# Graph network layer, 100,000 nodes, float32: relu written in place in PSUM, rounding of the hidden values on ScalarE, VectorE operations with one operand in PSUM

### Which function is being tuned?

```python
def mlp(h):
    return relu(h @ w1 + b1) @ w2 + b2
msgs = mlp(x[dst])                                  # x: (100000, 256) float32, 25000 edges
agg = segment_sum(msgs, src, num_segments=100000)
out = layernorm(x + mlp(x + agg), axis=-1)          # no scale, no shift, eps 1e-5
```

### What was edited?

In the node stage relu writes back into the PSUM tile that it reads, instead of to the SBUF tile `hid`. ACT, no longer POOL, then rounds that tile to `hh`, and DVE computes `hl` from the PSUM tile and `hh`. DVE adds x to `out_ps` itself instead of to the copy `ms`; it still waits for ACT's copy to `ms`, and PE's next layer 2 waits for DVE's sum instead of the copy. The next layer 1 that writes the hidden PSUM tile waits for `hl` instead of relu. POOL normalizes three of the four row blocks of a group instead of two, ACT one instead of two, and POOL issues the fetch of edge rows ahead of the normalization. DVE computes `xtl` ahead of the row statistics. In the edge stage relu and x + agg stay in PSUM in the same way (`x2` and `hid` are gone), PE runs layer 1 ahead of the transposes, and ACT and DVE have a new order. The new function `from_host` is true for each of the 196 groups, since TURN is 256: every group still takes the transposed x that the host sent, and the branches that transpose on the chip are not taken.

```diff
--- before.py
+++ after.py
@@ -12,6 +12,8 @@
 
 J = 4
 ROWS = J * P
+TURN = 256
+AJ = 1
 
 
 def gnn_kernel(nc, x, xt, src, dst, w1, w2, b1, b2, out):
@@ -83,7 +85,6 @@
         xtt = sb("xtt", [P, NT, KD, ROWS])
         xth, xtl = sb("xth", [P, 3, KD, ROWS], F32R), sb("xtl", [P, 2, KD, ROWS], F32R)
         xs = sb("xs", [P, NX, J, D])
-        hid = sb("hid", [P, 2, KD, ROWS])
         hh, hl = sb("hh", [P, 2, KD, ROWS], F32R), sb("hl", [P, 2, KD, ROWS], F32R)
         ys = sb("ys", [P, NY, J, D])
         ms = sb("ms", [P, NV, J, D])
@@ -94,7 +95,7 @@
 
         md = sb("md", [P, ND, J, D])
         same = sb("same", [P, NM, ROWS])
-        agg, x2 = xtt[:, 0:2], xtt[:, 2:4]
+        agg = xtt[:, 0:2]
 
         xt_ps = ps("xt_ps", [P, KD, ROWS])
         hid_ps = ps("hid_ps", [P, KD, ROWS])
@@ -116,8 +117,8 @@
         n_x = [sem(f"n_x{n}") for n in range(NX)]
         n_stored = [sem(f"n_stored{n}") for n in range(NY)]
         n_sent = [sem(f"n_sent{n}") for n in range(NV)]
-        n_high, n_low, n_layer1, n_relu, n_hh, n_hl, n_layer2, n_msg = (
-            sem(n) for n in ("n_high", "n_low", "n_layer1", "n_relu", "n_hh", "n_hl", "n_layer2", "n_msg"))
+        n_turned, n_high, n_low, n_layer1, n_relu, n_hh, n_hl, n_layer2, n_msg = (
+            sem(n) for n in ("n_turned", "n_high", "n_low", "n_layer1", "n_relu", "n_hh", "n_hl", "n_layer2", "n_msg"))
         n_y, n_stats, n_mv, n_std, n_rstd, n_shift, n_norm_a, n_norm_p = (
             sem(n) for n in ("n_y", "n_stats", "n_mv", "n_std", "n_rstd", "n_shift", "n_norm_a", "n_norm_p"))
 
@@ -144,6 +145,20 @@
 
             return len(range(slot, n, slots))
 
+        def from_host(g):
+
+            return g % TURN != TURN - 1
+
+        def copy_of(g):
+
+            return g - (g + 1) // TURN
+
+        def group_of(c):
+            return c + c // (TURN - 1)
+
+        def turned_here(g):
+            return (g + 1) // TURN
+
         @block.sync
         def _(sp):
             sp.wait_ge(s_pads, 1)
@@ -153,9 +168,11 @@
             sp.dma_start(b2row[:], b2.rearrange("(a n) -> a n", a=1).broadcast_to([P, D])).then_inc(s_weights, 16)
 
             def load_node(s):
-                if s >= NT:
-                    sp.wait_ge(n_low, s - NT + 1)
-                sp.dma_start(xtt[:, s % NT, :, :], xt[s]).then_inc(n_xt[s % NT], 16)
+                if from_host(s):
+                    c = copy_of(s)
+                    if c >= NT:
+                        sp.wait_ge(n_low, group_of(c - NT) + 1)
+                    sp.dma_start(xtt[:, c % NT, :, :], xt[c]).then_inc(n_xt[c % NT], 16)
                 if s >= NX:
                     sp.wait_ge(n_y, s - NX + 1)
                 n = s % NX
@@ -246,20 +263,15 @@
 
             pool.wait_ge(s_indices, 1)
             for g in range(NG + 3):
+                if g < ET:
+                    fetch_source(g)
                 m = g - 3
                 if m >= 0:
                     pool.wait_ge(n_shift, m + 1)
-                    for j in range(2, J):
+                    for j in range(AJ, J):
                         last = pool.tensor_scalar(ys[:, m % NY, j, :], ys[:, m % NY, j, :], rstd[:, m % 3, j:j + 1],
                                                   shift[:, m % 3, j:j + 1], ALU.mult, ALU.add)
                     last.then_inc(n_norm_p, 1)
-                if g < ET:
-                    fetch_source(g)
-                if g < NG:
-                    pool.wait_ge(n_relu, KD * (g + 1))
-                    if g >= 2:
-                        pool.wait_ge(n_layer2, g - 1)
-                    pool.tensor_copy(hh[:, g % 2, :, :], hid[:, g % 2, :, :]).then_inc(n_hh, 1)
                 if g < ET:
                     find_dst(g)
 
@@ -340,23 +352,35 @@
             pe.wait_ge(s_split, 1)
             pe.wait_ge(s_indices, 2)
 
-            for g in range(NG + 1):
-                if g < NG:
+            for g in range(-1, NG + 1):
+                t = g + 2
+                if 0 <= t < NG and not from_host(t):
+                    pe.wait_ge(n_x[t % NX], 16 * (t // NX + 1))
+                    if t >= TURN:
+                        pe.wait_ge(n_low, t - TURN + 1)
+                    transposes(xt_ps, xs, t % NX).then_inc(n_turned, 1)
+                if 0 <= g < NG:
                     pe.wait_ge(n_low, g + 1)
                     if g >= 2:
-                        pe.wait_ge(n_relu, KD * (g - 1))
+                        pe.wait_ge(n_hl, g - 1)
                     for m in range(KD):
                         layer1(node_hid_ps[g % 2], g % 3, g % 2, m).then_inc(n_layer1, 1)
                 m = g - 1
                 if m >= 0:
                     pe.wait_ge(n_hl, m + 1)
                     if m >= 1:
-                        pe.wait_ge(n_msg, m)
+                        pe.wait_ge(n_y, m)
                     layer2(m % 2).then_inc(n_layer2, 1)
 
-            pe.wait_ge(n_relu, KD * NG)
+            pe.wait_ge(n_hl, NG)
             pe.wait_ge(n_low, NG)
             for i in range(-2, EG + 1):
+                if 0 <= i < EG:
+                    pe.wait_ge(e_low, i + 1)
+                    if i >= 1:
+                        pe.wait_ge(e_hl, i)
+                    for m in range(KD):
+                        layer1(hid_ps, i % 3, i % 2, m).then_inc(e_layer1, 1)
                 t = i + 2
                 if t < EG:
                     pe.wait_ge(e_md[t % ND], 16 * J * (t // ND + 1))
@@ -365,19 +389,13 @@
                     transposes(xt_ps, md, t % ND).then_inc(e_turned, 1)
                     pe.wait_ge(e_source[t % NX], 16 * (t // NX + 1))
                     if t >= 1:
-                        pe.wait_ge(e_x2, t)
+                        pe.wait_ge(e_low, t)
                     transposes(hid2_ps, xs, t % NX).then_inc(e_turned_x, 1)
-                if 0 <= i < EG:
-                    pe.wait_ge(e_low, i + 1)
-                    if i >= 1:
-                        pe.wait_ge(e_relu, KD * i)
-                    for m in range(KD):
-                        layer1(hid_ps, i % 3, i % 2, m).then_inc(e_layer1, 1)
                 m = i - 1
                 if m >= 0:
                     pe.wait_ge(e_hl, m + 1)
                     if m == 0:
-                        pe.wait_ge(n_msg, NG)
+                        pe.wait_ge(n_y, NG)
                     else:
                         pe.wait_ge(e_y, m)
                     layer2(m % 2).then_inc(e_layer2, 1)
@@ -387,10 +405,14 @@
             act.wait_ge(s_weights, 16 * 4)
 
             def round_x(t):
-                act.wait_ge(n_xt[t % NT], 16 * (t // NT + 1))
+                if from_host(t):
+                    act.wait_ge(n_xt[copy_of(t) % NT], 16 * (copy_of(t) // NT + 1))
+                else:
+                    act.wait_ge(n_turned, turned_here(t))
                 if t >= 3:
                     act.wait_ge(n_layer1, KD * (t - 2))
-                nc.scalar.copy(xth[:, t % 3, :, :], xtt[:, t % NT, :, :]).then_inc(n_high, 1)
+                columns = xtt[:, copy_of(t) % NT, :, :] if from_host(t) else xt_ps[:]
+                nc.scalar.copy(xth[:, t % 3, :, :], columns).then_inc(n_high, 1)
 
             for g in range(-2, NG + 3):
                 m = g - 2
@@ -398,21 +420,23 @@
                     act.wait_ge(n_layer2, m + 1)
                     if m >= NV:
                         act.wait_ge(n_sent[m % NV], 16 * (m // NV))
-                        act.wait_ge(n_y, m - NV + 1)
                     nc.scalar.copy(ms[:, m % NV, :, :], out_ps[:]).then_inc(n_msg, 1)
                 for m in range(KD):
                     if 0 <= g < NG:
                         act.wait_ge(n_layer1, KD * g + m + 1)
-                        if g >= 2 and m == 0:
-                            act.wait_ge(n_hl, g - 1)
-                        nc.scalar.activation(hid[:, g % 2, m, :], node_hid_ps[g % 2][:, m, :], ACT.Relu,
+                        nc.scalar.activation(node_hid_ps[g % 2][:, m, :], node_hid_ps[g % 2][:, m, :], ACT.Relu,
                                              bias=b1c[:, m:m + 1]).then_inc(n_relu, 1)
                     if m == 0 and g + 2 < NG:
                         round_x(g + 2)
+                if 0 <= g < NG:
+                    act.wait_ge(n_relu, KD * (g + 1))
+                    if g >= 2:
+                        act.wait_ge(n_layer2, g - 1)
+                    nc.scalar.copy(hh[:, g % 2, :, :], node_hid_ps[g % 2][:]).then_inc(n_hh, 1)
                 m = g - 3
                 if m >= 0:
                     act.wait_ge(n_shift, m + 1)
-                    for j in range(2):
+                    for j in range(AJ):
                         last = nc.scalar.activation(ys[:, m % NY, j, :], ys[:, m % NY, j, :], ACT.Identity,
                                                     bias=shift[:, m % 3, j:j + 1], scale=rstd[:, m % 3, j:j + 1])
                     last.then_inc(n_norm_a, 1)
@@ -429,7 +453,18 @@
                         act.wait_ge(e_layer1, KD * (k - 2))
                     elif k == 0:
```

(88 more changed lines are left out.)

### What did one profiled run look like?

One profiled execution on the slowest core, in us unless ns is written; L12 is line 12 of the kernel. 1 busy time (PEld: TensorE's weight loads), 2 busy tenths in 40 slices (PEclk: granted clock), 3 DMA queues, 4 the chain that ended last, 5 costly groups with the idle time before them and its releaser, 6 DMA issues. The chain is left out here.

```text
span 1951.1 us, 32019 instructions
## 1 busy us (share of the span) xinstructions
PE 1702.9 (87%) x10618; PEld 1512.0 (77%) x10618; DVE 1596.8 (82%) x3690; ACT 1161.9 (60%) x1815; POOL 1496.5 (77%) x1387
## 2 busy tenths in 40 slices
PE   0199999999999999999999999999587877878875
PEld 0078888888888888888888888888477777777764
DVE  7878888888888888888888888888598788788784
ACT  0057676676767676767676667666355455544543
POOL 0068888888888888888888888888767777777775
PEclk9999999999999999999999999999899999989997
DMA  2079999999999999999999999997745455455531
GB/s 102 0 275 371 363 369 370 366 369 367 367 366 369 362 368 367 358 360 368 366 365 365 363 366 367 369 367 287 267 146 165 152 164 164 152 161 165 159 107 65
DMA packets 169533, 551.84 MB, mean 283 GB/s; under 512 B 31002, under 2 KB 31338, under 8 KB 169368
## 3 DMA queue, kind: packets, MB, share of 16 engines
q1 hardware_dynamic: 134872, 475.46, 67.1%
q0 software_dynamic: 34496, 74.32, 11.4%
HBM read 295.93 MB, written 256.64 MB: 283 GB/s over the span
## 5 line engine op out<-in xcount | busy, mean ns | idle before, releaser
L307 PE MATMUL out_ps<-w2h,hl 128*128 128x256 f32 x1960 | 558.0, 285 | 0.0
L307 PE MATMUL out_ps<-w2l,hh 128*128 128x256 f32 x1960 | 553.8, 283 | 0.0
L307 PE MATMUL out_ps<-w2h,hh 128*128 128x256 f32 x1960 | 551.6, 281 | 0.0
L298 PE MATMUL hid_ps<-xth,w1h 128*128 128x512 f32 x980 | 417.5, 426 | 16.9 <-DVE xtl L622 8.1
L408 ACT ACTIVATE hid<-hid_ps,b1c 128x512 f32<-128x512 f32 x392 | 270.5, 690 | 231.2 <-PE hid_ps L298 231.2
L236 POOL DMA_INDIRECT dst_idx<-in_dst_dram,edge_idx x196 | 379.6, 1937 | 31.1 <-issue 31.1
L600 DVE TENSOR_TENSOR hl<-hid,hh 128x1024 fp32r<-128x1024 f32 x196 | 240.1, 1225 | 187.5 <-POOL hh L262 187.5
L298 PE MATMUL hid_ps<-xth,w1l 128*128 128x512 f32 x980 | 391.7, 400 | 0.0
L298 PE MATMUL hid_ps<-xtl,w1h 128*128 128x512 f32 x980 | 391.1, 399 | 0.0
L307 PEld LDWEIGHTS out_ps<-w2h,hh 128*128 128x128 f32 x1960 | 369.2, 188 | 10.7
L307 PEld LDWEIGHTS out_ps<-w2l,hh 128*128 128x128 f32 x1960 | 370.6, 189 | 0.0
(11 more groups left out here) (90 smaller groups left out, 2442.1 us busy)
## 6 DMA issues: line engine op xcount, KB each, us to landing
xtt<-in_xt_dram SPq DMA_DIRECT2D x196, 512.0 KB
messages<-ms SPq DMA_DIRECT2D x196, 512.0 KB, 6.5
xs<-in_x_dram SPq DMA_DIRECT2D x195, 512.0 KB, 5.7
out_dram<-ys SPq DMA_DIRECT2D x195, 512.0 KB
sources<-xg SPq DMA_DIRECT2D x49, 512.0 KB, 8.4
xs<-sources SPq DMA_DIRECT2D x49, 512.0 KB, 3.7
same<-same_row SPq DMA_DIRECT2D x49, 256.0 KB, 3.7
xg<-in_x_dram,read_idx POOLq DMA_INDIRECT x196
```

What stands on the lines that cost most here:

```text
L298: done = nc.tensor.matmul(to[:, m, :], w[:, k, m * P:(m + 1) * P], v[:, n, k, :], start=(at == 0), stop=(at == len(parts) - 1))
L307: done = nc.tensor.matmul(out_ps[:, j, :], v[:, n, k, j * P:(j + 1) * P], w[:, k, :], start=False, stop=(at == len(parts) - 1))
```

### What were the times without the change?

| what | value |
|---|---|
| time, median of 3 runs | 1944.53 us (1940.36 to 1947.16) |
| the profiled execution, its own time and its span | 1952.93 us, 1951.1 us |
| busy share: PE, DVE, ACT, POOL | 87%, 82%, 60%, 77% |
| node stage, 400 to 700 us: busy PE, DVE, ACT, POOL | 297.60, 253.77, 209.32, 253.66 us of 300 |
| the same stretch: granted PE clock, DMA share | 1.00, 1.00 (367 GB/s) |
| edge stage, 1550 to 1700 us: busy PE, DVE, ACT, POOL | 118.72, 118.65, 76.10, 117.07 us of 150 |
| the same stretch: granted PE clock, DMA share | 0.92, 0.51 (160 GB/s) |
| POOL `hh` (L262), x196 | 1417 ns each |
| ACT relu (L408), x392; ACT `ms` (L402), x196 | 690 ns; 1017 ns each |
| DVE `hl` (L600), both inputs in SBUF, x196 | 1225 ns each, 187.5 us idle before them, waiting for POOL `hh` |
| edge stage, DVE `ys` from `out_ps` and `xs` (L634) | 1224 ns each |
| edge stage, POOL indirect DMA: L279 x196, L288 x196 | 1112 ns, 1066 ns each |

### What happened to the run time?

Faster: a run takes 4.6% less time than it did.

| | before | after |
|---|---|---|
| time, median of 4 runs each | 1945.85 us | 1856.71 us |
| ratio of the times, 95% interval | | 0.9536, 0.9501 to 0.9572 |
| span of the profiled execution | 1951.1 us | 1855.0 us |
| end of the last `ms` copy (end of the node stage) | 1374.68 us | 1313.03 us |
| from there to the end of the last scatter on POOL | 570.3 us | 535.8 us |

The spans differ by 96.1 us: 61.6 lie in the node stage and 34.5 behind it. The medians differ by 89.1 us only, because the profiled execution of the kernel before took 1952.93 us, 7.1 over its median; which stage those 7 us belong to is not known, so the stage gains are right to some microseconds.

The account below looks back on a forecast made before the run. A POOL and DVE loop was taken to bound the node stage, then PE; POOL's back-to-back indirect DMAs the edge stage. 1944.5 - 39 (node) - 33 (edge) = 1872 us, range 1840 to 1920.

Parts of the forecast that it names:

- the loop off the timeline of POOL: Node stage: normalize 1.09, fetch 0.99, round hh 1.44, DVE's hl and sum 1.22 each, row scale fill the 6.45 us period.
- the rounding's 1.44 us: Node stage: POOL's rounding of hh, counted at 1.44 us in the 6.45 us loop; the change takes it off POOL.
- PE's own work at 6.15 us a group: Node stage, next bound: layer 2's 28 matmuls take 3.35 us, layer 1's 12 about 2.8, together 6.15 us a group.
- 6.25 us as the likely period: Node stage: period expected after the change, above PE's 6.15 us because of DMA queues, ACT load and the ms loop.
- 39 us as the gain: Node stage: saving expected from a period of 6.25 us instead of 6.45.
- 59 us the most: Node stage: upper limit of the saving, 0.3 x 196 = 59 us, if the period fell to PE's 6.15 us.
- The DMA queues were thought to be near a limit: Node stage: queues at share 0.99 with 366 GB/s, while a 6.15 us period would ask for 384 GB/s.
- The loop through ACT's copy, DVE's sum and statistics and ACT's square root: Node stage: ms copy, sum, xtl, statistics, std, next ms, said to come to about 6 us.
- ACT's own load: Node stage: ACT's work rises from about 4.9 to 5.4 us a group, a reason to expect less than 59 us.
- 33 us of a possible 43: Edge stage: POOL's eight indirect DMAs lose 0.11 us each, 0.9 us a group, at most 43 us over 49 groups; 33 taken.
- DVE's 9.4 us a group: Edge stage: DVE's own work stays close below the new 10.2 us group, so 33 us was taken.
- The feared loss: Node stage: layer 2 waits for DVE's sum; missing by 0.7 us each group gives period 6.85, time 1990 us; slower 0.07.

### Why was the prediction right, and which terms were mis-sized?

Main cause: in the node stage (196 groups) a loop of waits through POOL and DVE, 6.45 us long, ran slower than PE's own 6.13 us of matmuls. The change took the rounding of the hidden values off POOL and with it the loop, and the stage ended 61.6 us earlier (1313.03 against 1374.68 us). The other 34.5 us of the span came from the edge stage, where POOL issues eight indirect DMAs a group back to back: they took 999 and 961 ns in the mean instead of 1112 and 1066, since they were no longer held up by DVE operations with both inputs in SBUF. (The times of stages come from one profiled execution of each kernel. In all the prediction took off 72 us; the medians differ by 89.1.)

How the loop reached PE is seen in these rows of the kernel before, each with its start, its length, and the idle time before it:

```profile
907.62 0.99 POOL L243 DMA_INDIRECT xg<-in_x_dram,read_idx  x1 [0.16 <-issue]
907.95 1.20 DVE L622 TENSOR_TENSOR xtl<-xtt,xth 128x1024 fp32r<-128x1024 f32 x1
...
908.87 0.29 PE L307 MATMUL out_ps<-w2h,hl 128*128 128x256 f32 x1
...
909.20 0.50 PE L298 MATMUL hid_ps<-xth,w1h 128*128 128x512 f32 x1
...
910.08 1.22 DVE L600 TENSOR_TENSOR hl<-hid,hh 128x1024 fp32r<-128x1024 f32 x1 [0.93 <-POOL hh L262]
...
911.22 1.22 DVE L608 TENSOR_TENSOR ys<-ms,xs 128x1024 f32<-128x1024 f32 x1
```

DVE waits 0.93 us a group for POOL's rounding, and `xtl`, which the next layer 1 needs, is last in DVE's list. It ends at 909.15, and layer 1 starts at 909.20, 0.33 us behind the start of the last matmul of layer 2, where 0.12 is the usual distance. The first matmul behind such a wait is longer too (0.50 us against 0.40), and layer 1 took 2.90 us against 2.80 after the change; together that is nearly all of the 0.32 us.

- The prediction read the loop off the timeline of POOL: normalize, fetch, round on POOL, then `hl`, sum and row scale on DVE, adding up to the period. That was right. With the rounding alone moved to ACT (and one row block of the normalization moved to POOL) the kernel before took 1886.36 us instead of 1950.24, and the period was 6.12 us. With nothing but POOL's fetch of edge rows moved ahead of the normalization it took 1888.79 us, at 6.15 us. Either one link out of the loop is enough. The prediction took the rounding's 1.44 us as it stood. In it are about 0.40 us of hold-up: with the fetch moved, the rounding started ahead of `xtl` and took 1.04. An estimate from these rows: without the hold-up the loop would be 6.45 - 0.40 = 6.05 us, already below PE's 6.13. So the hold-up by `xtl`, which reads two SBUF inputs in every kernel here, may be what made the loop the slower one; no run took it out alone.
- It put PE's own work at 6.15 us a group from the distances of matmul starts. Measured: 6.13 us, 2.80 for layer 1 and 3.33 for layer 2, and no kernel here that is free of the loop has a shorter period than 6.12.
- It then took 6.25 us as the likely period and 39 us as the gain, and called 59 us the most. This term was mis-sized; the node stage gave 61.6. Two of its reasons did not hold. The DMA queues were thought to be near a limit at share 0.99 and 366 GB/s; the changed kernel moved 386 GB/s at share 1.01, and DVE waited for a DMA for about 1 us in the whole node stage. The loop through ACT's copy, DVE's sum and statistics and ACT's square root was thought to come to about 6 us; ACT waits 0.37 us for PE ahead of each copy, so this loop had 0.37 us to spare and was about 5.8 us long (an estimate, 6.13 - 0.37). ACT's own load was put at 4.9 us before and 5.4 after by adding up instructions that partly overlap; the busy times are 4.5 and 5.0 us a group. And 59 was too low as the most, because PE's work was put at 6.15 us: the median distance from one copy to the next fell from 6.447 to 6.133 us, and 0.314 x 196 = 61.6.
- In the edge stage it took 33 us of a possible 43; 34.5 came. The mechanism held: with the operands of this stage back in SBUF the changed kernel took 1880.17 us, 23.5 more, and a gather beside `hl` took 1.86 us. But the new order of the engines' lists had a share of up to about 10 us that the prediction gave to the operands. The two sets of POOL instructions together got 42.7 us shorter, as the most of 43 said, and 7.6 us more idle time gave some of it back. It lies in the filling of the pipeline: from the first gather to the first scatter took 54.7 us after (1318.96 to 1373.67) against 48.1 before (1380.07 to 1428.14), a stretch in which POOL waits for the first normalized rows, the last wait being 19.91 us against 11.30. The prediction gave another reason for taking off 10 us, that DVE's 9.4 us a group was close to the new 10.2. DVE was busy about 8.9 us of each 10.3, and POOL did not wait for it.
- The feared loss was that layer 2, which now waits for DVE's sum, would start late. DVE's sum came 2.3 us after the last layer 2, as the prediction had it: it ends at 907.99 us and layer 2 starts at 908.32. These 0.33 us are to spare, so PE did not wait. That is narrow, but over the node stage PE was held up by this sum only once, near its end, for 2.5 us.

That two SBUF inputs of a DVE operation hold up POOL is seen in the traces here: a fetch of indices took 1.94 us beside `hl` before, and 0.98 beside `hl` after, with one of its inputs in PSUM. The Trainium skill, "GPSIMD Engine Reference", Key points, says that POOL shares its SBUF interfaces with VectorE, with contention for "DVE instructions in a 2-port perf mode or with two SBUF inputs"; the trace agrees for operations of 128x1024 with two SBUF inputs. Yet in the node stage of the changed kernel this changed nothing in the time: with all node operands back in SBUF the changed kernel took 1856.69 us against 1856.71, while POOL was busy 274 us of 300 instead of 220.

On the DMA rate, the Trainium skill, "HBM Reference", Specifications (TRN2), gives about 358 GB/s as the share of one core and about 425 GB/s for a core that streams alone; this kernel runs on one core and moved 386 GB/s (700 to 1000 us), between the two.

### What carries over to other kernels?

When the period of a stage is longer than the own work of its busiest engine, look for a sequence of instructions over two engines whose lengths add up to the period, and ask which link could run in someone's waiting time: here moving two lines, so that a fetch ran while POOL waited, gave nearly all that the larger change gave in that stage. A slow instruction counts only in such a loop or on an engine that sets the pace: the hold-up of POOL by DVE cost about 25 us in the edge stage, where POOL is back to back, and nothing in the node stage of the changed kernel, where POOL is in no loop that sets the pace. In the kernel before, its rounding was in such a loop, and there 0.40 us of hold-up were longer than the 0.32 us by which the loop exceeded PE's work. A DMA share of 1.00 is no proof of a limit as long as nobody waits for data.

### What was not expected of the hardware?

- An indirect DMA on POOL is held up only where it starts while such a DVE operation (128x1024, both inputs in SBUF) is already running. In the kernel before, counted from 110 us on, 289 indirect DMAs started in that way, and they took 0.83 us longer in the mean, up to 1.11. Another 252 were running when such an operation started, and 241 met none: none of these took over 0.07 us longer than the shortest of its kind. The DVE operations that started while an indirect DMA ran kept their length (191 sums, 1219 ns in the mean). POOL's rounding behaves otherwise: where it started ahead of `xtl`, in the kernel with only the fetch moved, it took 1.04 us and `xtl` took 1.59 in the mean, against 1.19 without it (with the rounding moved to ACT).
- A normalization of one row block on POOL took 554 ns before and 853 ns in the mean after, although its work is the same. It is the first of the three blocks alone that got longer: 1448 ns, the others 558 and 554. After the change the first block starts just behind the start of DVE's `xtl`, the one large operation of the node stage that still has both inputs in SBUF (908.37 and 908.19 us). With the rounding moved alone, where DVE computes the statistics at that time, three blocks took 1.62 us instead of 2.55.
- The DMA share stayed at about 1.00 while the rate rose from 366 to 386 GB/s.
- ACT's relu took 661 ns writing in place in PSUM against 690 ns writing to SBUF, and the rounding of 128x1024 values took 1014 ns on ACT from PSUM and 1052 from SBUF, against 1.44 us on POOL behind `xtl` and 1.04 ahead of it.
